# Recommender forward pass: top layers later in a pair with dots held twice, and a last block in seven chunks with one more tile fetched row by row

**Profiler page.** How to read it: one execution, slowest core, us unless ns; L and a number is a source line. 1 busy time by engine, 2 the same in 40 slices (tenths; PEclk the granted TensorE clock), 3 DMA queues, 4 the chain that set the end, 5 groups by cost and what they waited for, 6 DMA issues and landing times.

```text
span 519.9 us, 10622 instructions
## 1 busy us (share of the span) xinstructions
PE 360.9 (69%) x1888; PEld 302.9 (58%) x1888; DVE 283.5 (55%) x1137; ACT 89.2 (17%) x382; POOL 379.5 (73%) x407
## 2 busy tenths in 40 slices
PE   2677877667776666857657776667757667776784
PEld 1465756555665656747556664656647556565663
DVE  5156544657346475554666456474564666446474
ACT  1111111211201121011111111121121111111153
POOL 6777777777777777777777777777777777777760
PEclk9999957768677586877778687685876868676697
DMA  4222222222222222222222222222222222222210
GB/s 113 57 54 59 55 55 58 53 61 54 58 54 54 60 54 59 54 55 59 55 57 55 54 59 55 57 54 55 59 54 56 55 54 59 55 57 54 51 51 1
DMA packets 19514, 29.03 MB, mean 56 GB/s; under 512 B 10703, under 2 KB 12880, under 8 KB 19425
## 3 DMA queue, kind: packets, MB, share of 16 engines
q0 software_dynamic: 12832, 26.31, 20.0%
q1 hardware_dynamic: 4926, 1.62, 1.4%
q10 hardware_dynamic: 1680, 0.43, 0.4%
HBM read 28.31 MB, written 0.01 MB: 54 GB/s over the span
## 4 chain that ended last, share of the span: by engine, by line
ACTq 32%; PE 25%; DVE 14%; issue 13%; ACT 7%; POOL 6%; DMA 2%; POOLq 0%
ACTq L308 28%; DVE dots L420 12%; PE p_wide L513 11%; PE top_bank L547 10%; POOL gathered L265 6%; ACT vecs L284 6%; ACTq L305 4%; PE t_bank L498 2%; PE bottom_bank L478 2%; DMA gathered<-in_emb,rows 2%; DVE dots L427 1%; ACTq L282 0%; PE top_bank L555 0%; ACT prob L297 0%; DVE dots L448 0%
## 5 line engine op out<-in xcount | busy, mean ns | idle before, releaser
L265 POOL DMA_INDIRECT gathered<-in_emb,rows x401 | 378.8, 945 | 124.2 <-issue 116.9
L420 DVE COPY dots<-p_wide 26x56 f32<-26x56 f32 x992 | 242.4, 244 | 153.5 <-PE p_wide L513 140.4
L513 PE MATMUL p_wide<-vecs 128*128 128x104 f32 x992 | 173.7, 346 | 42.9 <-ACT vecs L284 42.9
L513 PEld LDWEIGHTS p_wide<-vecs 128*128 128x128 f32 x992 | 161.6, 255 | 55.8 <-issue 48.9
L284 ACT COPY vecs<-t_bank 128x494 f32<-128x494 f32 (+4 forms) x323 | 76.2, 303 | 420.3 <-PE t_bank L498 271.1
L498 PE MATMUL t_bank<-ident,gathered 128*128 128x128 f32 x401 | 104.1, 358 | 60.7 <-DMA gathered<-in_emb,rows 49.0
L498 PEld LDWEIGHTS t_bank<-ident,gathered 128*128 128x128 f32 x401 | 65.5, 182 | 88.9 <-DMA gathered<-in_emb,rows 66.0
L547 PE MATMUL top_bank<-dots,tw_pair 128*128 128x128 f32 x224 | 50.9, 416 | 46.8 <-DVE dots L420 40.5
L547 PEld LDWEIGHTS top_bank<-dots,tw_pair 128*128 128x128 f32 x224 | 46.2, 313 | 51.9 <-DVE dots L420 44.9
L407 DVE TENSOR_SCALAR top<-top_bank,square_sb 128x128 f32<-128x128 f32 x16 | 5.6, 351 | 52.3 <-PE top_bank L547 52.3
L478 PE MATMUL bottom_bank<-hidden,square_sb 128*128 128x128 f32 x64 | 16.0, 401 | 0.0
(11 more groups left out here) (27 smaller groups left out, 41.0 us busy)
## 6 DMA issues: line engine op xcount, KB each, us to landing
direct<-in_emb SPq DMA_DIRECT2D x1080, 0.5 KB
direct<-in_emb ACTq DMA_DIRECT2D x840, 0.5 KB
gathered<-in_emb,rows POOLq DMA_INDIRECT x401, 2.8
tw_pair<-in_pair_weights SPq DMA_DIRECT2D x1, 448.0 KB, 4.4
direct_at<-direct_byte SPq DMA_DIRECT2D x15, 0.5 KB, 3.7
square_sb<-in_square SPq DMA_DIRECT2D x1, 227.5 KB, 3.0
index_sb<-in_index SPq DMA_DIRECT2D x1, 195.0 KB, 3.1
first_sb<-in_first SPq DMA_DIRECT2D x1, 117.0 KB
```

Source lines behind the costliest of these rows:

```text
L265: nc.gpsimd.indirect_dma_start(gathered[:, par, k, :], None, table, bass.IndirectOffsetOnAxis(rows[:, b * GATHERS + k:b * GATHERS + k + 1] ...
L420: last = nc.vector.tensor_copy(to, at)
L513: last = nc.tensor.matmul(p_wide[m][:, cols:cols + QUADS * FIELDS], four.rearrange("p j f -> p (j f)"), four[:, :, 1:VECS], start=True, st ...
```

**Timings so far.**

| what | value |
|---|---|
| time, median of 3 | 523.53 us |
| profiled execution's own time | 521.89 us |
| span of that execution in the profile | 519.9 us |
| granted TensorE clock, mean | 0.774 |
| GpSimd busy | 379.5 us (73%), 407 instructions |
| TensorE matmul / weight load busy | 360.9 us (69%) / 302.9 us (58%) |
| VectorE busy | 283.5 us (55%) |
| ScalarE busy | 89.2 us (17%) |
| data moved | 29.03 MB, 56 GB/s |

**Computes.**

```python
h = jax.nn.relu(dense_x @ bw1 + bb1)
x_bottom = jax.nn.relu(h @ bw2 + bb2)
sparse_embs = emb_tables[field_idx, sparse_x]
combined = jnp.concatenate([x_bottom[:, None, :], sparse_embs], axis=1)
interactions = jnp.einsum('bfd,bgd->bfg', combined, combined)
rows, cols = np.triu_indices(N_FIELDS, k=1)
x_final = jnp.concatenate([x_bottom, interactions[:, rows, cols]], axis=-1)
t = jax.nn.relu(x_final @ tw1 + tb1)
t = jax.nn.relu(t @ tw2 + tb2)
return jax.nn.sigmoid(t @ tw3 + tb3)
```

**Patch.** Three things change. `dots` has two buffers, used by alternate pairs, and TensorE and VectorE work on the first half of a pair's even block before layer 1 and its relu of the pair before; layers 2 and 3 and the probability also move later. The last block has seven chunks of 4, 2, 2, 2, 1, 1 and 1 tiles, four banks of products (each in its own bank of `p_wide`), and VectorE copies 12, 12, 12 and 8 pieces of them, ScalarE 4, 4, 4 and 8. The last tile of the last block is fetched row by row into a third buffer, 92 rows by SyncE and 36 by ScalarE, so that GpSimd issues 400 gathers. At the start the transfers of the address columns are shared by SyncE and ScalarE.

```diff
-SP_ROWS = 72
-SP_LOAD = 24
-ACT_LOAD = 8
 DIRECT = 0
+SP_ROWS, SP_LOADS = 72, (24, 24, 24)
+ACT_LOADS = (8,) * 7
+END_SP_ROWS, END_SP_LOADS = 92, (32, 32, 28)
+END_ACT_LOADS = (12, 12, 12)
...
-    t_last = [(0, 4), (4, 8), (8, 10), (10, 12), (12, GATHERS)]
-    p_last = [(0, 4), (4, 8), (8, 12), (12, 14), (14, 16)]
+    t_last = [(0, 4), (4, 6), (6, 8), (8, 10), (GATHERS - 1, GATHERS), (10, 11), (11, 12)]
+    p_last = [(0, 4), (4, 8), (8, 12), (12, 16)]
+    LAST = GATHERS - 1
...
-        direct = sb("direct", [P, 2, EMB])
+        direct = sb("direct", [P, 3, EMB])
         gathered = sb("gathered", [P, 2, GATHERS, EMB])
         vecs = sb("vecs", [P, 2, BLOCK, QUAD])
 
-        dots = sb("dots", [P, RUN, PAIR])
+        dots = sb("dots", [P, 2, RUN, PAIR])
...
-            return p_wide[m // 2 % 2][:, BANK * (m % 2):BANK * (m % 2 + 1)]
+            return p_wide[m // 2][:, BANK * (m % 2):BANK * (m % 2 + 1)]
...
-            direct_rows(TURNS - 1, 1, "sp_last", True)
+            direct_rows(TURNS - 2, 1, "sp_last", True)
+            direct_rows(TURNS - 1, 2, "sp_end", False, END_SP_LOADS)
...
-                gather_block(2 * i + 1, 1, True, [k for k in range(GATHERS) if k != DIRECT])
+                fetched = (DIRECT, LAST) if i == PAIRS - 1 else (DIRECT,)
+                gather_block(2 * i + 1, 1, True, [k for k in range(GATHERS) if k not in fetched])
...
-                for to, at in last_pieces(m, range(QUADS // 2, QUADS)):
+                for to, at in last_pieces(m, range(2 if m == 3 else 3, QUADS)):
...
                 vectors(2 * i, 0, 3)
                 if not first:
-                    probability(i - 1)
                     act.wait_ge(s_prod, NP * (2 * i))
                 ahead(i, half, 3, first)
                 vectors(2 * i + 1, 1, 0)
                 ahead(i, half, 4, first)
                 vectors(2 * i + 1, 1, 1)
+                if not first:
+                    probability(i - 1)
                 ahead(i, half, 5, first)
                 vectors(2 * i + 1, 1, 2)
                 ahead(i, half, 6, first)
@@ -339,20 +350,33 @@
                 act.wait_ge(s_prod, NP * (2 * i - 1))
                 for c in range(NT):
                     vectors(2 * i, 0, c)
-                probability(i - 1)
+                    if c < len(END_ACT_LOADS):
+                        ahead(i, 2, c, False, END_ACT_LOADS, END_SP_ROWS)
                 act.wait_ge(s_prod, NP * (2 * i))
                 vectors(2 * i + 1, 1, 0, t_last)
-                for c in range(1, len(t_last)):
-                    vectors(2 * i + 1, 1, c, t_last)
-                    last_kept(c - 1)
-                last_kept(len(t_last) - 1)
-
+                vectors(2 * i + 1, 1, 1, t_last)
+                probability(i - 1)
+                last_kept(0)
+                vectors(2 * i + 1, 1, 2, t_last)
+                vectors(2 * i + 1, 1, 3, t_last)
+                last_kept(1)
+                vectors(2 * i + 1, 1, 4, t_last)
+                vectors(2 * i + 1, 1, 5, t_last)
+                vectors(2 * i + 1, 1, 6, t_last)
+                last_kept(2)
+                last_kept(3)
...
-                for to, at in last_pieces(m, range(QUADS // 2)):
+                for to, at in last_pieces(m, range(2 if m == 3 else 3)):
                     last = nc.vector.tensor_copy(to, at)
                 last.then_inc(s_dots_v, 1)
 
-            def pair(i, first=False, last=False):
-                if not first:
-                    products_kept(2 * i - 1, 1, 1)
+            def pair(i, pd, first=False, last=False):
+                if not first:
+                    products_kept(1 - pd, 2 * i - 1, 1, 1)
+                bottom_relu(i)
+                products_kept(pd, 2 * i, 0, 0)
+                if not first:
                     relu1(i - 1)
-                bottom_relu(i)
+                products_kept(pd, 2 * i, 0, 1)
                 if not first:
                     relu2(i - 1)
-                products_kept(2 * i, 0, 0)
-                products_kept(2 * i, 0, 1)
                 if last:
                     for m in range(len(p_last)):
                         last_kept(m)
                 else:
                     hidden_relu(i + 1)
-                    products_kept(2 * i + 1, 1, 0)
+                    products_kept(pd, 2 * i + 1, 1, 0)
...
-            def last_products(m):
-
-                g0, g1 = p_last[m]
-                pe.wait_ge(s_vecs, NT * B_LAST + m + 1)
-                if m < 2 * NP:
-                    pe.wait_ge(s_dots_v, NP * (B_LAST - 1) + m // 2 + 1)
+            def last_transposes(c):
+
+                if c >= 2:
+                    pe.wait_ge(s_vecs, NT * B_LAST + c - 1)
                 else:
-                    pe.wait_ge(s_dots_v, NP * B_LAST + m - 2 * NP + 1)
-                    pe.wait_ge(s_dots_a, m - 2 * NP + 1)
+                    pe.wait_ge(s_vecs, NT * (B_LAST - 1) + c + NT - 1)
+                k0, k1 = t_last[c]
+                for k in range(k0, k1):
+                    at = gathered[:, 1, k, :]
+                    if k == DIRECT:
+                        pe.wait_ge(s_direct_sp[1], 16 * SP_ROWS * (PAIRS // 2))
+                        pe.wait_ge(s_direct_act[1], 16 * ACT_ROWS * (PAIRS // 2))
+                        at = direct[:, 1, :]
+                    elif k == LAST:
+                        pe.wait_ge(s_direct_sp[2], 16 * END_SP_ROWS)
+                        pe.wait_ge(s_direct_act[2], 16 * (P - END_SP_ROWS))
+                        at = direct[:, 2, :]
+                    else:
+                        pe.wait_ge(s_gather[1][k], 16 * PAIRS)
+                    last = nc.tensor.transpose(t_bank[c % 2][:, (k - k0) * P:(k - k0 + 1) * P], at, ident[:])
+                last.then_inc(s_trans, 1)
+
+            def last_products(c, m, g0, g1, end=False):
+
+                pe.wait_ge(s_vecs, NT * B_LAST + c + 1)
+                pe.wait_ge(s_dots_v, NP * (B_LAST - 1) + m // 2 + 1)
                 for g in range(g0, g1):
                     four = vecs[:, 1, QUADS * g:QUADS * (g + 1), :]
-                    cols = (g - g0) * QUADS * FIELDS
+                    cols = (g - p_last[m][0]) * QUADS * FIELDS
                     last = nc.tensor.matmul(last_bank(m)[:, cols:cols + QUADS * FIELDS],
                                             four.rearrange("p j f -> p (j f)"), four[:, :, 1:VECS],
                                             start=True, stop=True)
-                last.then_inc(s_prod, 1)
-
-            def layer1(i, first, last=False):
+                if end:
+                    last.then_inc(s_prod, 1)
+
+            def layer1_dense(i, first):
 
                 if not first:
                     pe.wait_ge(s_top1, i)
                 nc.tensor.matmul(top1_bank[:, 0:PAIR], tw1_dense, vecs[:, :, :, 0], start=True, stop=False)
+
+            def layer1(i, pd, last=False):
 
                 if last:
                     pe.wait_ge(s_dots_v, NP * B_LAST + len(p_last))
@@ -544,7 +590,7 @@
                 else:
                     pe.wait_ge(s_dots_v, NP * 2 * (i + 1))
                 for g in range(RUN):
-                    last = nc.tensor.matmul(top1_bank[:, 0:PAIR], tw1_pair[:, g, :], dots[:, g, :],
+                    last = nc.tensor.matmul(top1_bank[:, 0:PAIR], tw1_pair[:, g, :], dots[:, pd, g, :],
                                             start=False, stop=(g == RUN - 1))
                 last.then_inc(s_top1_sum, 1)
...
-            def pair(i, half=None, fetched=0, first=False, second=False, last=False):
+            def pair(i, pd, half=None, fetched=0, first=False, second=False, last=False):
 
                 transposes(2 * i, 0, 0, i, first)
                 if not first:
                     products(2 * i - 1, 1, 1, False)
                 transposes(2 * i, 0, 1, i, first)
                 if not first:
-                    layer1(i - 1, second)
+                    layer1_dense(i - 1, second)
                 bottom_layer(i)
                 transposes(2 * i, 0, 2, i, first)
+                products(2 * i, 0, 0, first)
+                if not first:
+                    layer1(i - 1, 1 - pd)
+                transposes(2 * i, 0, 3, i, first)
+                if last:
+                    last_transposes(0)
+                else:
+                    transposes(2 * i + 1, 1, 0, i, False, t_chunks, half, fetched)
+                products(2 * i, 0, 1, first)
                 if not first:
                     layer2(i - 1, second)
-                products(2 * i, 0, 0, first)
-                transposes(2 * i, 0, 3, i, first)
-                if not first:
+                if last:
+                    last_transposes(1)
                     layer3(i - 1)
-                transposes(2 * i + 1, 1, 0, i, False, t_last if last else t_chunks, half, fetched)
-                products(2 * i, 0, 1, first)
-                if last:
-
-                    for c in range(1, len(t_last)):
```

(106 more changed lines are left out.)

8 lines of the change are left out of this document (4 added, 4 removed).

**Outcome.** New time over old: 1.0059, so slower.

The changed kernel takes 525.43 us (median of 14; 524.93 to 525.87) against 522.36 us before, measured again beside it (median of 14; 520.83 to 524.94), a ratio of 1.0059 with a 95% interval of 1.0047 to 1.0071. It is 3.1 us slower. The span of its profiled execution is 523.5 us in place of 519.9.

What follows compares the result with a forecast made beforehand. GpSimd's gather pace was taken to bound the loop, VectorE's copies the end. Terms -1.8, +0.9 and +1.5, less up to 1.5, gave about -0.5 us: 522.8 us forecast, range 520.2 to 525.2.

Steps and rivals of the forecast that it cites:

- The loop runs at GpSimd's pace, and moving the top layers in it gives nothing: Whole loop: GpSimd issues one gather every 1.25 us without waiting; moving top layers gives nothing before the last pair.
- VectorE's copies set the end, not the last gather: End of kernel: VectorE's dots copies until 512.65 bound it; taking one gather off, 1.25 us, is not on the last path.
- The even block's copies start 4 us sooner, at 492.4: Last pair: products ahead of layer 1 start near 490.3, copies near 492.4; second half's copies end near 502.8, not 504.6, -1.8.
- Layer 3 stalls the last block: Before the last block's first products: relu, layer 3 and four products leave VectorE idle some 1.5 us.
- Four more copies on VectorE, +0.9 us: Last block: VectorE has 44 copies in place of 40, at 0.20 us each 8.9 us in place of 8.03.
- Up to 1.5 us back if the second half's products come sooner: Last pair: up to 1.5 us comes off the sum if the second half's products come sooner.
- Nothing at the start: Start of the kernel: the prediction had no term for any cost or gain there.
- the strongest other way: Last block: longer VectorE bubble, ScalarE's delayed probability in it, last copies near 515, time 526 us; slower by over 0.5%: 0.06.

**Why the prediction was wrong.**

The prediction was 522.8 us, a range of 520.2 to 525.2, and 0.06 for slower by over 0.5%. The kernel took 525.43 us against 522.36 before, slower by 0.59%. The main cause is the new place of layer 3 of the pair before in the last pair, ahead of the first products of the last block. With it put behind the first eight groups of products, together with the probability that follows it, the kernel took 522.64 us, 2.8 us less. The step of the forecast that failed is the price of that stall, 1.5 us of idle VectorE where 3.0 were measured; a gain put too high and two costs left out add to it.

- **The loop runs at GpSimd's pace, and moving the top layers in it gives nothing: right as far as the time shows.** GpSimd issues a gather every 1.25 us after the change too. With the last pair alone put back as before, and the loop's new order and the double buffer kept, the kernel took 521.93 us, 0.9999 of before (interval 0.9985 to 1.0013). TensorE's mean granted clock of 0.738 in that run, against 0.774 before, cost nothing there. The zero is a balance, though: that run has the late start described below, and yet its layer 1 of the pair before started 0.98 us sooner than before the change (488.62 against 489.60 us). A small gain of the new order and the cost of the start may cancel; they were not run apart.
- **VectorE's copies set the end, not the last gather: right.** The last gather starts at 503.04 us and VectorE's copies end at 516.02. With the last tile gathered again the kernel took 524.40 us, so one gather less brought nothing, and its row fetches cost some 1 us: a gathered tile of the last pair was transposed 3.37 us after the start of its gather with row fetches beside it, 2.49 us without. The prediction had no term for that.
- **The even block's copies start 4 us sooner, at 492.4: wrong in size, and the largest miss ahead of the stall.** They started at 495.18, 1.1 us sooner than before. The products ahead of them were put at 490.3, after the dense relu; they stand in TensorE's order behind a transpose whose tile was there only at 491.42. That tile was late in part by the two costs that the forecast left out: the products started at 490.60 us with the second buffer zeroed later and at 490.74 us without the row fetches, in place of 491.69. They were then priced at the 2.03 us of before, but took 3.45 us, in a stretch whose granted clock was 0.52, close to the half level of 1.2 GHz. TensorE had been busy for only 1.25 us of the four before it. Layer 1, which had stood behind such a wait before the change, took 3.25 us there and 1.75 us behind the products: the slow stretch stayed about where it was, and the new order put the products that VectorE waits for into it. The copies ended at 503.7 in place of the forecast 502.8.
- **Layer 3 stalls the last block: the right mechanism, mis-sized.** The forecast gave VectorE 1.5 us of idle time for relu, layer 3 and four products. From the end of the even block's copies at 503.70 to the first copy of the last block at 506.72 it was 3.02 us. TensorE had waited 3.52 us for the relu, its granted clock then was 0.50 of full, and the products took 2.04 us in place of 1.04 at full clock in the run with layer 3 moved. ScalarE could not start on the last block's dots either, 506.72 us in place of 501.72 before. The Trainium skill, page "TensorE: Matmul & The Clock Gate", section "What's actually happening", says of this clock that "the default state is throttled, and activity releases the throttle"; the trace agrees, with 0.50 behind the stall and, with the stall gone, 1.00 in the four microseconds from 500 to 504.
- **Four more copies on VectorE, +0.9 us: too small, they cost 1.27 us, 9.30 against 8.03.** Four at 0.20 us are 0.8 us, which makes 8.8 and not the 8.9 of the forecast. The rest is that before the change the copies of the last two of the five chunks were half as wide (26x14, 173 ns each, against 198 ns for 26x28), and now none is. An even share is no cure here: with 32 copies on each engine the kernel took 527.71 us, and ScalarE ended last, since it must also write `vecs` for the next chunk.
- **Up to 1.5 us back if the second half's products come sooner: nothing came.** They ended at 499.28 us, while VectorE was still at the copies of the first half, up to 499.31.
- **Nothing at the start: an omission.** Doubling `dots` took its memset from 0.81 to 1.55 us, ahead of the gather addresses, and the first gather from 3.56 to 4.50 us. With the second half zeroed behind the addresses the kernel took 524.19 us, 1.2 us less. With this and layer 3 later it took 521.73 us, 3.7 us less than the changed kernel and 0.9998 of before (0.9987 to 1.0010). By the ratios to the kernel before, measured again beside each run, the gains are somewhat smaller: 2.5 us for layer 3 later, 0.8 for the later zeroing, 0.7 without the row fetches, 3.2 for the first two together.

The sum was -1.8 us for an earlier end of the even block's copies, +0.9 for more copies and +1.5 for the stall, less up to 1.5, which it took for about 1.1. The profile shows -0.9 (503.70 against 504.59), +1.27 and +3.0, with nothing to take off: +3.36 us at the final layer 1. The sum's -0.5 on the 523.53 us then known gives 523.0 us, not the 522.8 that was forecast. The direction named as the strongest other way, a longer stall with a last copy near 515 us, is what happened, and 0.06 was too little for it: every term of the gain was a best case.

What stays open: of the 1.2 us and 1.0 us that came back with the later zeroing and with the gathered tile, the profiles show 0.15 and 0.23 us at the start of the final layer 1 and 0.85 and 0.61 us in its length, by a higher granted clock (0.61 and 0.57 from 516 to 520 us, against 0.50). Why the clock changed there was not tested. In the changed kernel with its old last pair the late start did not show in the time at all. With layer 3 and the zeroing both later, the last pair still brings nothing over the kernel before: VectorE's last copies start 1.46 us sooner (503.16 against 504.62), and the 44 of them take 1.20 us longer.

**What to carry to other kernels.**

When an in-order engine's queue gets a small dependent step moved ahead of large independent work, look up what that step waits for: here 0.59 us of layer 3 held up the last block for 3.5 us, and two other engines with it. A larger buffer also costs its initialisation, and this can count in full if it stands ahead of what paces the kernel; here it cost about 1 us in one last pair and did not show in the other. A stall of TensorE is to be priced twice, once as the wait and once as slower matmuls behind it, and a new order is to be priced with the durations of the clock it will find, not with those of the old place.

**What the runs showed of the hardware that was not expected.**

- In the changed kernel's last pair the 16 matmuls of the even block's first half took 3.45 us (3.58 in the five variants that keep its order there) and the 16 of the second half 2.03 us. In the two kernels whose last pair has layer 1 ahead of them, they took 2.03 us and layer 1 took 3.25 and 3.36 us. In the changed kernel the granted clock was 0.52 from 491 to 495 us, 1.00 from 495 to 500 and 0.50 from 504 to 507.
- Row transfers of SyncE and ScalarE beside GpSimd's gathers made a gathered tile come 0.9 us later (3.37 against 2.49 us from the start of the gather to the transpose), though the DMA engines were busy for only 0.21 to 0.24 of the time. The size varies: in the loop of the changed kernel, with 41 to 50 row transfers issued in 10 us in place of 35 in 6, gathers landed in 2.6 to 3.1 us (medians of nine), and in stretches of other runs without row transfers in 2.4 to 2.6 us.
- The final layer 1, the same 14 matmuls in every run, took 2.51 to 3.36 us.
- VectorE zeroed 128x896 elements of f32 in 0.81 us and 128x1792 in 1.55 us, 0.83 ns for each element more.
